# A Flamingo-style block on one Trainium2 core: the mLSTM's causal selection on GpSimd replaced by a term that a matmul adds to the exponents

## The chip, the cores and the metric

The kernel is one program on one core of a Trainium2 chip. Its time is the device time of one execution, in microseconds (us), and the number to predict is the median of several runs. The engines are called PE (TensorE, the matmul engine; PEld is its loading of weights), DVE (VectorE), ACT (ScalarE), POOL (GpSimd) and SP (the queue that issues most of the DMAs). They run at the same time and wait for each other by semaphores; each engine works through its own list of instructions in order.

## The reference

Four residual blocks follow each other on `x` of 4 x 256 x 256 (batch, tokens, features): an mLSTM (a recurrent layer in its parallel form) whose keys and values are `ctx`, a feed-forward layer of 1024 with quantised inputs of its GELU, an attention with 16 query heads and 4 key heads of width 128, and a mixture of 8 experts. The change touches the mLSTM alone, which for each of 16 heads of width 16 computes

```python
ltr = jnp.tril(jnp.ones((s, s), dtype=bool))
log_fg = jnp.where(ltr, fg_mat[:, :, 1:, 1:], -jnp.inf)
log_D = log_fg + jnp.transpose(ig, (0, 1, 3, 2))
max_log_D = jnp.max(log_D, axis=-1, keepdims=True)
D = jnp.exp(log_D - max_log_D)
qk = jnp.einsum('bhsd,bhtd->bhst', qh, kh) / jnp.sqrt(jnp.asarray(dh, q.dtype))
C = qk * D
normalizer = jnp.maximum(jnp.abs(C.sum(-1, keepdims=True)), jnp.exp(-max_log_D))
Cn = C / (normalizer + EPS)
h = jnp.einsum('bhst,bhtd->bhsd', Cn, vh)
```

A key that comes later than the query has the weight 0, because its exponent is minus infinity.

## The kernel before, in words

The program is a row of blocks with a barrier between them: a first layer norm (`first_layernorm`), the gates and their running sums (`mlstm_rows`), then `mlstm_and_ffn`, in which the mLSTM and the feed-forward layer run together, then the attention (`gqa_attention`) and the experts (`experts`). No planner sets the order: each engine's list is written out by hand.

`mlstm_and_ffn` goes through six steps k = 0 to 5. In step k the engines work on the heads of batch k (k below 4), on the first half of the feed-forward layer of batch k-1, and on the second half of that of batch k-2. The heads of a batch are done in four units u = 0 to 3: a unit is one block of 128 queries (`blk`) against the same 128 keys, for 8 of the 16 heads. Keys stand on the partitions and queries on the free axis. What the second block of queries needs of the first block of keys comes from a state of 16 x 17 per head (`state`, `carry`), so that every unit is a triangle.

A unit passes these stations:

- PE, `decay` (lines 691 to 705): the exponents of 8 heads x 128 x 128 in two banks of PSUM (`b_eps`). Per bank one matmul of 512 columns (`Gr` as weights, `selr` moving, 32 rows deep) and four of 128 columns (`selr` as weights, `Mr` moving, 32 rows deep).
- ACT, `exponential` (line 471): one activation of 128 x 1024 from `b_eps` into `b_E`.
- POOL, `mask` (line 427): an in-place `affine_select` of 128 x 1024, which writes 0 where the key is later than the query.
- PE, `scores` (line 716): `kT` times `Qm`, two matmuls of 512 columns, 64 rows deep, into `b_sps`. Being of float32, each stands as two in the trace.
- DVE, `product` (line 545): `b_C` = `b_sps` x `b_E`. It waits for `scores_done` and for `masked`.
- PE, `values` (line 729): eight matmuls of 17 columns with `b_C` as 128 x 128 weights, into `b_pvps`; 16 in the trace.

PE's list for step k is in `body` (line 790): decay 0, scores 0, state, decay 1, scores 1, values 0, decay 2, scores 2, values 1, carry, decay 3, scores 3, values 2, the feed-forward layer's first matmuls (`up`, line 773), values 3. The second matmuls of the feed-forward layer (`down`, line 785) are spread between the units from step 2 on, and the transposes of its layer norms (`turn`, line 759) stand before scores 3 and values 2.

POOL's list (line 431) has, beside the four masks of a step, a copy of `kT`, the inverse roots of the head norm (`rsqrt_heads`, line 422, twice) and of the layer norm (`rsqrt_ln`), and a scaling after the rounding (line 459).

Of the kernel before, what the change touches and what calls it, by code (L numbers as in the profile page):

```python
# [8 lines left out]
F32R = mybir.dt.float32r  # L9
# [5 lines left out]
P = 128  # L15
# [10 lines left out]
HALF = P // M_DH  # L26
# [34 lines left out]
C_TRI = C_ONES + P  # L61
# [146 lines left out]

def mlstm_rows(nc, zps, gates_done, gate_b, sel, const, cols, hi, low, selr, ident, loads, meanwhile):

# [8 lines left out]
    with ExitStack() as st:  # L219
        m = Memory(nc, st)  # L220
# [7 lines left out]
        dup = m.sb("a_dup", [P, 2, S_LEN])  # L228
        ones = m.sb("a_ones", [P, S_LEN])
        ex = m.sb("a_ex", [P, 4, P])  # L230
        cps = m.ps("a_cps", 1)
# [3 lines left out]
        ones_done = m.sem("a_ones_done")  # L235
# [5 lines left out]
        with nc.Block() as block:  # L241
# [23 lines left out]
            def _(dve):  # L265
# [3 lines left out]
                dve.tensor_scalar(z[:, :], zps[:, 0, 0:S_LEN], gate_b[:, 0:1], None, ALU.add).then_inc(z_done, 1)  # L269
                dve.memset(ones[:, :], 1.0).then_inc(ones_done, 1)  # L270
                dve.tensor_copy(selr[:, :], sel[:, :])

                dve.wait_ge(z_done, 1)
# [3 lines left out]
                dve.wait_ge(row_step, 1)  # L277
                dve.wait_ge(ones_done, 1)
                dve.tensor_tensor_scan(F[:, :], ones[:, :], logf[:, :], 0.0, ALU.mult, ALU.add).then_inc(row_step, 1)
# [24 lines left out]

def mlstm_and_ffn(nc, X, lnT, ctx, ctxT, cols, hi, low, selr, scale_row, const, ident, w1, w2, gains, lnT2, sc,
                  angle, arg_ready, w1_ready, w2_ready, ctx_ready, meanwhile, a):
# [12 lines left out]
    UNITS = TPB * HH  # L319
    QTR = FC // 4  # L320
    TAIL = 8
    with ExitStack() as st:
        m = Memory(nc, st)
# [46 lines left out]
        exp_done = m.sem("b_exp_done")  # L370
        masked = m.sem("b_masked")
        prod_done = m.sem("b_prod_done")
# [33 lines left out]
        with nc.Block() as block:  # L406
# [3 lines left out]
            def _(pool):  # L410
# [13 lines left out]

                def mask(b, u):
                    pool.wait_ge(exp_done, UNITS * b + u + 1)
                    pool.affine_select(out=E[:, u % 2, :, :], in_=E[:, u % 2, :, :], compare_op=ALU.is_ge,
                                       fill=0.0, base=0, pattern=[[0, HALF], [1, P]],
                                       channel_multiplier=-1).then_inc(masked, 1)

                for k in range(B + 2):
                    heads, ffn, rest = k < B, 1 <= k <= B, k >= 2
                    if heads:

                        wait_for(pool, scores_done, UNITS * k)
                        pool.tensor_scalar(kT[:, :, :], ctxT[:, :, k * S_LEN:(k + 1) * S_LEN], 1.0, 1.0,
                                           ALU.mult, ALU.mult).then_inc(k_ready, 1)
                        mask(k, 0)
                    if ffn:
# [3 lines left out]
                        rsqrt_heads(k - 1, 0)  # L443
                    if heads:
                        mask(k, 1)
                    if ffn:
                        rsqrt_heads(k - 1, 1)
                    if heads:
                        mask(k, 2)
                    if ffn:  # L450
                        rsqrt_ln(k - 1, 0)
                    if rest:
                        rsqrt_ln(k - 2, 1)
                    if heads:
                        mask(k, 3)
                    if ffn:
# [52 lines left out]
            def _(dve):  # L509
# [29 lines left out]
                def product(b, u):  # L539

                    dve.wait_ge(scores_done, UNITS * b + u + 1)
                    dve.wait_ge(masked, UNITS * b + u + 1)
                    if u >= 2:
                        dve.wait_ge(pv_done, UNITS * b + u - 1)
                    dve.tensor_tensor(C[:, u % 2, :, :].rearrange("p (a h) s -> p a (h s)", a=2), sps[:, :, :],
                                      E[:, u % 2, :, :].rearrange("p (a h) s -> p a (h s)", a=2),
                                      ALU.mult).then_inc(prod_done, 1)
# [142 lines left out]
            def _(pe):  # L690
                def decay(b, u):
# [4 lines left out]
                    wait_for(pe, exp_done, UNITS * b + u)  # L696
                    for half in range(2):
                        pe.matmul(eps_[:, half, :], Gr[:, b * S_LEN + blk * P:b * S_LEN + (blk + 1) * P],
                                  selr[:, (hh * 2 + half) * 512:(hh * 2 + half + 1) * 512], start=True, stop=False)
                        for n in range(4):  # L700
# [1198 lines left out]
def flamingo(nc, t, out):  # L1899

    with ExitStack() as stack:
# [56 lines left out]
        with ExitStack() as lstm:  # L1958
# [9 lines left out]
            angle_step = m.sem("angle_step")  # L1968
            rows = lstm.enter_context(ExitStack())
            sel = Memory(nc, rows).sb("sel", [32, M_HEADS * P])  # L1970
            ctx_in = m.sem("ctx_in")
# [72 lines left out]
            def angles_beside_norm(dve):  # L2044
                dve.wait_ge(const_in, 16)
                for n in range(6):
# [3 lines left out]
                            gates_of_x, angles_beside_norm)  # L2050
            mlstm_rows(nc, zps, gates_done, gate_b, sel, const, cols, hi, low, selr, ident,
                       [(bias_in, 16), (sel_in, 16), (const_in, 16)], loads_beside_rows)
            rows.close()
            mlstm_and_ffn(nc, X, lnT, ctx, ctxT, cols, hi, low, selr, scale_row, const, ident, w1, w2, gains,
                          lnT2, sc, angle, (angle_step, 18), (w1_in, 16), (w2_in, 16), (ctx_in, 16), loads_beside_heads,
# [80 lines left out]
```

## Time and profile before

| | us |
|---|---|
| median of 3 runs | 819.93 |
| lowest and highest run | 817.95, 824.48 |
| the profiled execution | 820.14 |
| its span, first to last instruction | 818.4 |
| mean granted clock of PE | 0.926 of full |

| engine | busy us | share | instructions |
|---|---|---|---|
| PE | 725.0 | 89% | 3696 |
| PEld | 546.7 | 67% | 3696 |
| DVE | 540.2 | 66% | 1256 |
| ACT | 362.9 | 44% | 734 |
| POOL | 299.3 | 37% | 438 |

The busy time of an engine says how long it had an instruction in work, not how fast it was. PE has a clock that the chip grants at full (2.4 GHz, shown as 1.0) or at half (1.2 GHz, shown as 0.5), and the page shows it in tenths for 40 equal slices. `mlstm_and_ffn` lies between 33 and 236 us of the span, and the part of it that has heads between 34 and 192 us.

### The profile page before, as it was taken

Reading aid. Unit: us, or ns where it says so; the run is one execution under the profiler, and the core shown is the slowest. Engines: PE = TensorE matmul, PEld = TensorE weight load, DVE = VectorE, ACT = ScalarE, POOL = GpSimd, SP = SyncE. Lnnn points to the kernel's source line nnn. Section 1 sums busy time; section 2 is a strip of 40 time slices with the busy share of each in tenths; the row PEclk is TensorE's granted clock in tenths of the full one; section 3 lists DMA queues with packets and bytes.
Section 4 is the critical chain, followed back from the end, with each engine's and each line's share of the span. In section 5 each row is a group of like instructions: output and inputs, shape, how many; then the busy total and the mean of one; then the engine's idle time right before and its main releaser. Section 6 shows DMA issues by size and latency. Waiting matters only on the chain. (4 is left out here: it accounts for less than half of the span.)

```text
span 818.4 us, 10982 instructions
## 1 busy us (share of the span) xinstructions
PE 725.0 (89%) x3696; PEld 546.7 (67%) x3696; DVE 540.2 (66%) x1256; ACT 362.9 (44%) x734; POOL 299.3 (37%) x438
## 2 busy tenths in 40 slices
PE   3499999997567899999999998999998999679996
PEld 2287877776443578775787775778766888536664
DVE  5535476764458788886988867889859887413332
ACT  1312132323215676664766665666656566311110
POOL 1012443344247343471454633445615443201111
PEclk9555699999789999999999999999999999879999
DMA  7720000000039970000000000000011035060000
GB/s 202 275 85 1 1 0 2 1 1 0 1 118 338 324 275 1 1 2 14 0 15 13 1 2 14 1 14 14 1 61 43 14 133 191 13 207 17 11 19 9
DMA packets 22454, 49.77 MB, mean 61 GB/s; under 512 B 3152, under 2 KB 13778, under 8 KB 21728
## 3 DMA queue, kind: packets, MB, share of 16 engines
q1 hardware_dynamic: 20320, 45.60, 16.8%
q0 software_dynamic: 1360, 3.21, 1.1%
q8 instruction: 30, 0.49, 0.2%
q10 hardware_dynamic: 720, 0.27, 0.2%
q14 instruction: 24, 0.20, 0.1%
HBM read 45.87 MB, written 20.88 MB: 82 GB/s over the span
## 5 line engine op out<-in xcount | busy, mean ns | idle before, releaser
L1077 POOL TENSOR_SCALAR c_probs<-c_probs,c_inv 128x512 f32<-128x512 f32 x128 | 88.6, 692 | 231.7 <-DVE c_inv L1240 231.0
L1129 ACT ACTIVATE c_probs<-c_sps,c_bias,c_scale 128x512 f32<-128x512 f32 x128 | 99.5, 777 | 113.2 <-DVE c_bias L1235 112.4
L1228 DVE TENSOR_REDUCE c_nmax<-c_sps 128x1 f32<-128x512 f32 x128 | 87.8, 686 | 43.7 <-PE c_sps L1423 42.6
L1447 PE MATMUL c_ops<-c_PTh,c_Vh 128*128 128x256 f32 x256 | 90.5, 354 | 3.1 <-DVE c_PTl L1245 1.5
L1363 PE MATMUL c_pps<-later,c_kvT 128*128 128x512 f32 x180 | 87.7, 611 | 5.9 <-DMA c_kvT<-in_ctxT 3.6
L1245 DVE TENSOR_TENSOR c_PTl<-c_tps,c_PTh 128x512 fp32r<-128x512 f32 x128 | 87.5, 683 | 7.1 <-ACT c_PTh L1134 7.1
L1432 PE MATMUL c_tps<-const,c_probs 128*128 128x128 f32 x512 | 76.8, 272 | 0.0
L1134 ACT ACTIVATE c_PTh<-c_tps 128x512 fp32r<-128x512 f32 x128 | 75.5, 590 | 2.9 <-PE c_tps L1432 2.6
L1460 PE MATMUL c_wps<-wo,c_attnT 128*128 128x256 f32 x256 | 75.4, 380 | 0.0
L1423 PE MATMUL c_sps<-c_KTh,c_qTh 128*128 128x512 f32 x128 | 68.6, 536 | 6.3 <-DVE c_qTl L1252 3.5
L1447 PE MATMUL c_ops<-c_PTh,c_Vl 128*128 128x256 f32 x256 | 72.1, 282 | 0.0
L1447 PE MATMUL c_ops<-c_PTl,c_Vh 128*128 128x256 f32 x256 | 72.0, 281 | 0.0
L1447 PEld LDWEIGHTS c_ops<-c_PTh,c_Vh 128*128 128x128 f32 x256 | 48.2, 188 | 25.6 <-DVE c_PTl L1245 11.8
L1432 PEld LDWEIGHTS c_tps<-const,c_probs 128*128 128x128 f32 x512 | 59.6, 140 | 3.3 <-issue 2.1
L1363 PEld LDWEIGHTS c_pps<-later,c_kvT 128*128 128x128 f32 x180 | 34.7, 195 | 33.4 <-issue 29.9
L1447 PEld LDWEIGHTS c_ops<-c_PTl,c_Vh 128*128 128x128 f32 x256 | 48.3, 189 | 11.5 <-issue 8.9
L1050 POOL TENSOR_TENSOR c_rn<-c_ve,const 128x4 f32<-128x4 f32 x48 | 50.2, 1047 | 4.0
L471 ACT ACTIVATE b_E<-b_eps 128x1024 f32<-128x1024 f32 x16 | 16.4, 1023 | 78.2 <-PE b_eps L702 78.2
L1423 PE MATMUL c_sps<-c_KTh,c_qTl 128*128 128x512 f32 x128 | 50.8, 397 | 0.0
L1423 PE MATMUL c_sps<-c_KTl,c_qTh 128*128 128x512 f32 x128 | 50.5, 395 | 0.0
L1447 PEld LDWEIGHTS c_ops<-c_PTh,c_Vl 128*128 128x128 f32 x256 | 48.2, 188 | 0.0
L1893 POOL DMA_INDIRECT out<-g_ys,g_xs x15 | 14.8, 985 | 84.8 <-DVE g_ys L1869 84.8
(247 smaller groups left out, 1535.7 us busy)
## 6 DMA issues: line engine op xcount, KB each, us to landing
sorted_x<-in_empty SPq DMA_DIRECT2D x1, 16416.0 KB, 54.0
shared<-in_gate SPq DMA_DIRECT2D x8, 512.0 KB, 54.3
later<-in_up SPq DMA_DIRECT2D x8, 512.0 KB, 4.2
last<-in_down SPq DMA_DIRECT2D x8, 512.0 KB, 8.2
g_xs<-sorted_x SPq DMA_DIRECT2D x15, 256.5 KB, 3.7
later<-in_wqT SPq DMA_DIRECT2D x1, 2048.0 KB, 9.0
wo<-in_woT SPq DMA_DIRECT2D x1, 2048.0 KB, 14.2
X<-in_x SPq DMA_DIRECT2D x2, 512.0 KB, 5.8
```

Source lines behind the costliest of these rows:

```text
L471: act.activation(E[:, u % 2, :, :].rearrange("p (a h) s -> p a (h s)", a=2), eps_[:, :, :], ACT.Exp).then_inc(exp_done, 1)
L1050: pool.tensor_tensor(rn[:, r, :], ve[:, r, :], const[:, C_NEGHALF:C_NEGHALF + REP], ALU.pow).then_inc(rn_done, 1)
L1077: pool.tensor_scalar(probs[:, i % 3, :], probs[:, i % 3, :], inv[:, i:i + 1], 1.0, ALU.mult, ALU.mult).then_inc(normed, 1)
L1129: act.activation(probs[:, i % 3, :], sps[:, i % 2, :], ACT.Exp, bias=bias[:, i:i + 1], scale=scale[:, i:i + 1], accum_out=total[:, i:i + 1 ...
L1134: act.activation(PTh[:, i // 2 % 2, :, i % 2, :], tps[:, i % 2, :].rearrange("p (k s) -> p k s", k=KT_TILES), ACT.Copy).then_inc(pt_high, 1)
L1228: dve.tensor_reduce(nmax[:, i:i + 1], sps[:, i % 2, :], AX.X, ALU.max, negate=True).then_inc(max_done, 1)
L1245: dve.tensor_tensor(PTl[:, i // 2 % 2, :, i % 2, :], tps[:, i % 2, :].rearrange("p (k s) -> p k s", k=KT_TILES), high, ALU.subtract).then_ ...
L1363: last = pe.matmul(proj_bank(r, early), kvT[:, c, tok * P:(tok + 1) * P], w, start=(c == 0), stop=(c == DC - 1))
L1423: last = pe.matmul(sps[:, i % 2, :], q[:, n, i % REP, :], k[:, kv, :], start=(j == 0), stop=(j == 2))
L1432: last = pe.transpose(tps[:, i % 2, k * P:(k + 1) * P], probs[:, i % 3, k * P:(k + 1) * P], ident)
L1447: last = pe.matmul(ops[:, 0, 0:2 * P], v[:, k, kv * HD:(kv + 1) * HD], pt[:, pair % 2, k, :, :].rearrange("p h s -> p (h s)"), start=(k == ...
L1460: last = pe.matmul(wps[:, 0, 0:D], attnT[:, h % 4, :], wo[:, h, :], start=(h == 0), stop=(h == HEADS - 1))
```

## The change

The selection on POOL goes, with its semaphore, and `product` waits for the exponential in its place. In `mlstm_rows` DVE builds two new tiles of 128 x 128 once: `later_keys`, which is 0 where the key is not later than the query and -1e30 where it is, and `identr`, the identity; both are float32r. In `decay` a matmul of 512 columns with `identr` as weights and `later_keys` repeated four times as the moving operand now starts each bank of `b_eps`, so that the exponential of a later key is 0.

```diff
@@ mlstm_rows
         ones = m.sb("a_ones", [P, S_LEN])
+        tri = m.sb("a_tri", [P, P])
...
                 dve.memset(ones[:, :], 1.0).then_inc(ones_done, 1)
+                dve.tensor_tensor(tri[:, :], const[:, C_TRI:C_TRI + P], ident, ALU.add).then_inc(ones_done, 1)
                 dve.tensor_copy(selr[:, :], sel[:, :])
+                dve.tensor_copy(identr[:, :], ident)
+                dve.wait_ge(ones_done, 2)
+                dve.tensor_scalar(later_keys[:, :], tri[:, :], -1.0, 1.0e30, ALU.add, ALU.mult)
...
-                dve.wait_ge(ones_done, 1)
+                dve.wait_ge(ones_done, 2)
@@ mlstm_and_ffn
-                def mask(b, u):
-                    pool.wait_ge(exp_done, UNITS * b + u + 1)
-                    pool.affine_select(out=E[:, u % 2, :, :], in_=E[:, u % 2, :, :], compare_op=ALU.is_ge,
-                                       fill=0.0, base=0, pattern=[[0, HALF], [1, P]],
-                                       channel_multiplier=-1).then_inc(masked, 1)
...
                     dve.wait_ge(scores_done, UNITS * b + u + 1)
-                    dve.wait_ge(masked, UNITS * b + u + 1)
+                    dve.wait_ge(exp_done, UNITS * b + u + 1)
...
                     for half in range(2):
+                        pe.matmul(eps_[:, half, :].rearrange("p (n s) -> p n s", n=4), identr[:, :],
+                                  later_keys[:, :].unsqueeze(1).to_broadcast([P, 4, P]), start=True, stop=False)
                         pe.matmul(eps_[:, half, :], Gr[:, b * S_LEN + blk * P:b * S_LEN + (blk + 1) * P],
-                                  selr[:, (hh * 2 + half) * 512:(hh * 2 + half + 1) * 512], start=True, stop=False)
+                                  selr[:, (hh * 2 + half) * 512:(hh * 2 + half + 1) * 512], start=False, stop=False)
```

The four calls of `mask` in POOL's list (`mask(k, 0)` to `mask(k, 3)`) go with it.

On PE, this is decay and scores of the first unit of step 0, and the state after them, in the changed kernel; its line 691 is line 698 of before, 695 is 702, 709 is 716 and 732 is 739.

```order
L689 MATMUL b_eps<-later_keys,identr 128x512
L691 MATMUL b_eps<-selr,b_Gr 128x512
L695 MATMUL b_eps<-b_Mr,selr 128x128 x4
L689 MATMUL b_eps<-later_keys,identr 128x512
L691 MATMUL b_eps<-selr,b_Gr 128x512
L695 MATMUL b_eps<-b_Mr,selr 128x128 x4
L709 MATMUL b_sps<-b_Qm,b_kT 128x512 x2
L732 MATMUL b_stps<-b_V,b_KU 128x136 x2
```

The two rows of line 689 are new, in each of the 16 units; nothing else on PE has moved.

On POOL, this is step 1 of `mlstm_and_ffn` before (`b_kT` is the copy of the keys, `b_hve` and `b_rs` are the inverse roots of the head norm, `f_lve` and `f_rstd` those of the layer norm):

```order
L436 TENSOR_SCALAR b_kT<-shared 128x512 [waits b_scores_done]
L427 AFFINE_SELECT b_E<-b_E 128x1024 [waits b_exp_done]
L441 TENSOR_SCALAR b_hve<-b_vsum 128x32 [waits b_var_done]
L422 TENSOR_TENSOR b_rs<-b_hve,const 128x16 [waits b_hve_done]
L427 AFFINE_SELECT b_E<-b_E 128x1024 [waits b_exp_done]
L422 TENSOR_TENSOR b_rs<-b_hve,const 128x16 [waits b_hve_done]
L427 AFFINE_SELECT b_E<-b_E 128x1024 [waits b_exp_done]
L414 TENSOR_SCALAR f_lve<-f_mv 128x2 [waits f_mv_done0]
L417 TENSOR_TENSOR f_rstd<-f_lve,const 128x2 [waits f_lve_done0]
L427 AFFINE_SELECT b_E<-b_E 128x1024 [waits b_exp_done]
```

and the same step in the changed kernel:

```order
L434 TENSOR_SCALAR b_kT<-shared 128x512 [waits b_scores_done]
L438 TENSOR_SCALAR b_hve<-b_vsum 128x32 [waits b_var_done]
L426 TENSOR_TENSOR b_rs<-b_hve,const 128x16 [waits b_hve_done] x2
L418 TENSOR_SCALAR f_lve<-f_mv 128x2 [waits f_mv_done0]
L421 TENSOR_TENSOR f_rstd<-f_lve,const 128x2 [waits f_lve_done0]
```

The four selections are gone, and the inverse roots of the head norm follow each other with nothing between them.

## Rows read from the trace of the kernel before

**Rows 1.** The page, slices: PE's clock in tenths, 40 equal slices of the span.

```profile
span 818.4 us, 10982 instructions
PEclk9555699999789999999999999999999999879999
```

**Rows 2.** Busy time by stretch: PE (x), PEld, DVE, ACT, POOL, then clock, DMA, GB/s.

```profile
34.50:72.50 38.00, 38.00 (x140) 30.12 (x140) 13.71 (x22) 4.09 (x4) 4.96 (x5) 0.50 0.30 108
72.50:78.80 6.30, 6.30 (x20) 4.22 (x20) 4.61 (x10) 2.30 (x3) 1.09 (x1) 0.50 0.00 0
78.80:82.20 3.40, 3.40 (x23) 2.48 (x23) 1.61 (x4) 1.02 (x1) 2.21 (x2) 0.99 0.00 0
82.20:95.90 13.70, 13.70 (x56) 11.58 (x55) 8.49 (x16) 1.02 (x1) 7.52 (x6) 0.50 0.00 0
...
112.90:116.40 3.50, 3.50 (x9) 1.48 (x8) 3.26 (x8) 0.78 (x1) 1.09 (x1) 0.51 0.00 0
...
140.30:143.70 3.40, 3.40 (x9) 2.71 (x9) 0.94 (x2) 0.00 (x0) 0.00 (x0) 0.50 0.00 0
...
153.90:157.30 3.40, 3.40 (x9) 1.41 (x7) 3.19 (x7) 0.15 (x1) 1.09 (x1) 0.51 0.00 0
...
181.20:184.60 3.40, 3.40 (x11) 2.77 (x11) 0.00 (x0) 0.55 (x1) 0.00 (x0) 0.51 0.00 0
```

**Rows 3.** POOL's line 427 (ns min/median/max), then waits from 34 to 192 us.

```profile
L427 POOL TENSOR_SCALAR_AFFINE_SELECT b_E<-b_E x16: 1091/1093/1403, 38.4 to 177.5; 128x1024 f32<-128x1024 f32 x16
...
DVE b_C L545 <- POOL b_E L427: 34.4, 9, 5.9
...
PE f_fps L759 <- DVE f_ln L622: 2.4, 2, 1.6
```

**Rows 4.** PE in order of time, a unit of batch 0: start, us, instruction.

```profile
48.72 0.79 PE L698 MATMUL b_eps<-selr,b_Gr 32*128 32x512 f32 x1
49.31 0.94 PE L702 MATMUL b_eps<-b_Mr,selr 32*128 32x128 f32 x4
50.06 0.73 PE L698 MATMUL b_eps<-selr,b_Gr 32*128 32x512 f32 x1
50.59 0.94 PE L702 MATMUL b_eps<-b_Mr,selr 32*128 32x128 f32 x4
51.47 2.08 PE L716 MATMUL b_sps<-b_Qm,b_kT 64*128 64x512 f32 x4
...
53.47 3.59 PE L729 MATMUL b_pvps<-b_V,b_C 128*128 128x17 f32 x16
```

**Rows 5.** The same of a unit of batch 2.

```profile
125.70 0.50 PE L698 MATMUL b_eps<-selr,b_Gr 32*128 32x512 f32 x1
126.04 0.55 PE L702 MATMUL b_eps<-b_Mr,selr 32*128 32x128 f32 x4
126.44 0.45 PE L698 MATMUL b_eps<-selr,b_Gr 32*128 32x512 f32 x1
126.73 0.55 PE L702 MATMUL b_eps<-b_Mr,selr 32*128 32x128 f32 x4
127.21 1.13 PE L716 MATMUL b_sps<-b_Qm,b_kT 64*128 64x512 f32 x4
```

**Rows 6.** PE in the attention: two neighbouring float32r matmuls, 128 rows by 512 columns.

```profile
304.71 0.40 PE L1423 MATMUL c_sps<-c_KTl,c_qTh 128*128 128x512 f32 x1
304.95 0.40 PE L1423 MATMUL c_sps<-c_KTh,c_qTl 128*128 128x512 f32 x1
```

**Rows 7.** DVE in order of time: one instruction during and one without a selection.

```profile
88.19 1.46 DVE L601 TENSOR_TENSOR b_hn<-b_hn,scale_row 128x512 f32<-128x512 f32 x1
...
127.27 0.69 DVE L601 TENSOR_TENSOR b_hn<-b_hn,scale_row 128x512 f32<-128x512 f32 x1
```

**Rows 8.** DVE in order of time in `mlstm_rows`: a wait, and a 128 x 128 instruction.

```profile
26.64 0.43 DVE L275 SCALAR_TENSOR_TENSOR a_logf<-a_z,a_soft 128x256 f32<-128x256 f32 x1 [1.39 <-ACT a_soft L258]
...
29.90 0.28 DVE L292 TENSOR_TENSOR a_ex<-a_g,a_M 128x128 f32<-128x128 f32 x1
```

More of the change, by code:

```diff
@@ L206, in _, with mlstm_rows @@
                                    ACT.Copy).then_inc(stored, 1)
-def mlstm_rows(nc, zps, gates_done, gate_b, sel, const, cols, hi, low, selr, ident, loads, meanwhile):
+def mlstm_rows(nc, zps, gates_done, gate_b, sel, const, cols, hi, low, selr, later_keys, identr, ident, loads, meanwhile):
     with ExitStack() as st:
@@ L302, in _, with mlstm_and_ffn @@
                                       ALU.mult)
-def mlstm_and_ffn(nc, X, lnT, ctx, ctxT, cols, hi, low, selr, scale_row, const, ident, w1, w2, gains, lnT2, sc,
+def mlstm_and_ffn(nc, X, lnT, ctx, ctxT, cols, hi, low, selr, later_keys, identr, scale_row, const, ident, w1, w2, gains, lnT2, sc,
                   angle, arg_ready, w1_ready, w2_ready, ctx_ready, meanwhile, a):
@@ L370, in mlstm_and_ffn @@
         exp_done = m.sem("b_exp_done")
-        masked = m.sem("b_masked")
         prod_done = m.sem("b_prod_done")
@@ L437, in _ @@
                                            ALU.mult, ALU.mult).then_inc(k_ready, 1)
-                        mask(k, 0)
                     if ffn:
@@ L443, in _ @@
                         rsqrt_heads(k - 1, 0)
-                    if heads:
-                        mask(k, 1)
                     if ffn:
                         rsqrt_heads(k - 1, 1)
-                    if heads:
-                        mask(k, 2)
                     if ffn:
@@ L453, in _ @@
                         rsqrt_ln(k - 2, 1)
-                    if heads:
-                        mask(k, 3)
                     if ffn:
@@ L1969, in flamingo @@
             rows = lstm.enter_context(ExitStack())
+            later_keys = m.sb("later_keys", [P, P], F32R)
+            identr = m.sb("identr", [P, P], F32R)
             sel = Memory(nc, rows).sb("sel", [32, M_HEADS * P])
@@ L2050, in flamingo @@
                             gates_of_x, angles_beside_norm)
-            mlstm_rows(nc, zps, gates_done, gate_b, sel, const, cols, hi, low, selr, ident,
+            mlstm_rows(nc, zps, gates_done, gate_b, sel, const, cols, hi, low, selr, later_keys, identr, ident,
                        [(bias_in, 16), (sel_in, 16), (const_in, 16)], loads_beside_rows)
             rows.close()
-            mlstm_and_ffn(nc, X, lnT, ctx, ctxT, cols, hi, low, selr, scale_row, const, ident, w1, w2, gains,
+            mlstm_and_ffn(nc, X, lnT, ctx, ctxT, cols, hi, low, selr, later_keys, identr, scale_row, const, ident, w1, w2, gains,
                           lnT2, sc, angle, (angle_step, 18), (w1_in, 16), (w2_in, 16), (ctx_in, 16), loads_beside_heads,
```

## The prediction, made before the changed kernel ran

> **What bounds the kernel now.** I read the page's slices first, to see where PE is slow; then the busy time by stretch; then who waited for whom; and last PE's instructions in order of time. The page shows PE's clock at full nearly everywhere but in the second to fifth slices, 20 to 102 us, where it reads 5 and then 6 [rows 1]. That is where the changed code begins. By stretch, PE is busy for 38.00 of the 38.00 us between 34.5 and 72.5, at a clock of 0.50, and it stays full and at 0.50 until 78.8 and again from 82.2 to 95.9 [rows 2]. So through batch 0 and most of batch 1 PE is the bound, at half its clock: 38.0 + 6.3 + 13.7 = 58 us. Later there are four short stretches at 0.5 of 3.4 to 3.5 us, 13.7 us in all [rows 2].
>
> The waits are where the profile could mislead. The selection costs POOL 16 x 1.09 us, and DVE waited for it 34.4 us in nine places [rows 3], the largest wait of the stage. But DVE's wait costs only what somebody waits for DVE. PE never waits for the product: after decay of a unit it has scores and values of others to do, and of PE's waits in this stage the only ones with DVE's later work behind them are two before the transposes of a layer norm, 2.4 us together, the longer one 1.6 [rows 3]. The chain exponential, selection, product is shorter than PE's own list.
>
> **What the change removes.** The 16 selections. Of DVE's 34.4 us of waiting nearly all comes back to DVE, and I count it as nothing, because PE's list covers it; if that cover were gone, one selection with its two hand-overs, some 1.2 us per unit, would be the price. There is a second effect on DVE: an instruction of two inputs that takes 0.69 us alone took 1.46 us while a selection ran [rows 7]. That is gone too, and the instruction ahead of the transposes is among those that gain. Together with the inverse roots, which no longer stand behind a selection, this and PE's own lateness (below) take away the 2.4 us of waits before the transposes: **-2.4 us**.
>
> **What it adds off the path.** Three DVE instructions of 128 x 128 in `mlstm_rows`. The nearest row took 0.28 us [rows 8], so 3 x 0.28 = 0.8 us, and a hand-over between two of them. They stand ahead of the instruction that waited 1.39 us for ACT [rows 8], which covers them: 0. If the cover failed, 0.8 us would be the bound.
>
> **What it adds on the path.** Two matmuls of 512 columns per unit, 32 in all, on the engine that is full. What one costs there is the distance of starts, not its duration. At half clock the existing matmul of 512 columns takes 49.31 - 48.72 = 0.59 and 50.59 - 50.06 = 0.53 us from its start to the next [rows 4]; at full clock 126.04 - 125.70 = 0.34 and 126.73 - 126.44 = 0.29 us [rows 5]. Those are 32 rows deep and the new one is 128 deep; a float32r matmul of 128 rows in the attention was followed by the next after 0.24 us [rows 6], so the depth adds nothing. I take 0.56 at half clock and 0.31 at full. The bounds are 0.24 at full clock (all weight loads hidden) and the full durations 0.79 and 0.50 (nothing overlaps). As the clock stands in the trace before, all four units of batch 0 and two of batch 1 run at half: 12 x 0.56 + 20 x 0.31 = 12.9 us. With nothing else changed that is 12.9 - 2.4 = +10.5 us.
>
> **What it may change in the clock.** Decay and scores together last 53.47 - 48.72 = 4.75 us at half clock; the decay alone 51.47 - 48.72 = 2.75 against 127.21 - 125.70 = 1.51 us at full [rows 4, 5]. So work at half clock takes 1.82 times as long, and each microsecond of it that runs at full clock instead gives back 0.45 us. What raises the clock? In the order of PE's list, it rose at 78.8 us just after scores and state, at 95.9 just after the carry, and after each of the four short stretches just after the feed-forward matmuls: matmuls 64 or 128 rows deep with 136 to 512 columns. It did not rise in batch 0, where there is the 32-row decay, and the values, whose 17 columns stand against a weight load of 128 [rows 2, 4]. It fell at 82.2 and at 112.9, 140.3, 153.9 and 181.2 after waits, 32-row decay or values. So PE being busy is not what counts; deep matmuls with many columns are. The new matmul is of that kind: 128 deep, 512 columns, twice in every decay. With it, decay and scores hold more of such work than the stretch ahead of the rise at 78.8.
>
> Here the Trainium skill says otherwise. Its page "TensorE: Matmul & The Clock Gate", section "What's actually happening", has the full clock follow from how busy the PE has been, a sustained busy stretch being enough. The trace does not agree: 38.00 us of 38.00 busy, and a clock of 0.50 throughout. By that rule extra matmuls on an engine already full could not move the clock, and the time would be that of the first rival below.
>
> How much of the 58 us turns? In batch 0, the four values of 3.59 us [rows 4] are 14.4 us that should stay slow, or turn the clock down again, and the first decay with its scores, 4.75 us, passes before anything rises: 19 of 38 us stay slow and 19 turn. In batch 1, of 20 us one set of values and some of a decay stay, and 16 turn. Together 35 us, which give back 35 x 0.45 = **-15.7 us**. Of the four short stretches the two at 112.9 and 153.9 follow a batch's first decay, which now has its deep matmuls; I take these two as gone: 6.9 x 0.45 = **-3.1 us**. The new matmuls then cost a little less, with four units at half clock in place of six: 8 x 0.56 + 24 x 0.31 = **+11.9 us**.
>
> **The sum** is 11.9 - 2.4 - 15.7 - 3.1 = -9.3 us against the profiled execution's 820.1, whose span is 818.4 with 1.7 around it. It stands 0.2 above the median of the runs shown, 819.9, so the same sum holds for the median: about **811 us**.
>
> **The rivals.**
>
> 1. *The clock stays as it is* (slower). The identity's zeros, or float32r, might not count, or the matmuls might still be too thin between values. For it: batch 0 holds scores, 2.0 us of 64-row work in each unit [rows 4], and did not rise. Against it: the stretch ahead of 78.8 has no more than these and a state. The point from which it decides is PE's clock between 40 and 72 us: at 0.50 throughout, this rival holds. Time 820.1 + 10.5 = 831; with the full durations, 12 x 0.79 + 20 x 0.50 - 2.4 = +17.1, 837. Chance 0.20. It is also the case that the rule of the Trainium skill above gives.
> 2. *The clock turns only in batch 1.* Batch 0 stays at 0.50, the 16 us of batch 1 turn: 8 x 0.56 + 24 x 0.31 = 11.9, less 2.4, less 16 x 0.45 = 7.2, gives +2.3, 822 us, and with one or two short stretches gone 819 to 822. For it: the one rise of before in decay and scores was in batch 1. Chance 0.15.
> 3. *Everything turns.* All 58 and 13.7 us go: 32 x 0.31 = 9.9, less 2.4, less 71.7 x 0.45 = 32.3, gives -24.8, 795 us. Against it: the values, which remain. Chance 0.05. That the selection itself had bounded the stage, with PE waiting on the product by way of DVE, would end in the same place; no row of PE's waits speaks for it.
>
> My forecast has 0.60, with a range of its own from 803 to 817, since where the rises fall among the units may shift by one or two units of 4.75 us, each worth 2.1 us, and the three runs of before spread over 6.5 us themselves.
>
> **Range and chances.** From 802 to 831: it leaves out the third rival, the upper half of the first and a thin tail of the forecast, 0.19 together. A change of less than 1% (8.2 us) can hardly be told from none here. Faster by more than that, under 811.7: 0.36 of the forecast's 0.60 and the third rival, 0.41. Within it: 0.24 of the forecast, 0.12 of the second rival and 0.02 of the first, 0.38. Slower by over 1%: 0.18 and 0.03, 0.21.
>
> **What would show it.** PE's clock by stretch: at 1.0 in parts of the 34 to 72 us of before, with rises after decay and scores, right; 0.50 until 78 us, the first rival. Distances between starts around the new matmul: 0.5 to 0.6 us at half clock, 0.3 at full; 0.8 or 0.5 would mean the weights' loads or the repeated operand cost more. DVE's product should start right after exponential or scores, and PE should still not wait for it; a wait of PE's values on `b_C` would mean that, at full clock, DVE's or ACT's chain has become the next bound, and then part of the -15.7 is not had. The instruction that waited 1.39 us in `mlstm_rows` should wait some 0.6 us. No PE wait before the transposes: the -2.4 is right. From the attention on everything should be as before, only shifted.

## The result

The changed kernel takes 830.4 us (median of 4 runs, 828.9 to 834.9) against 819.7 for the kernel before: 1.013 times as long, 95% interval 1.007 to 1.019. That is slower, where 811 was forecast; 831 stood at the end of the range and was the first rival's time. Its profiled execution took 828.9 us with a span of 827.1. Every ratio in this document leaves out executions over 1.5% above the fastest of their kernel, because executions of one program differ in PE's clock; by that e9's ratio stands on 8 of 12 executions, e11's on 2 of 6 and e16's on 4 of 6, and e10 has none.

Busy time by stretch of the changed kernel (columns as in [rows 2]):

```profile
31.90:61.90 30.00, 29.98 (x97) 21.53 (x98) 9.27 (x13) 3.07 (x3) 0.00 (x0) 0.50 0.38 137
61.90:68.80 6.90, 6.90 (x49) 5.41 (x47) 3.27 (x6) 1.02 (x1) 0.62 (x1) 0.99 0.01 2
68.80:99.40 30.60, 30.60 (x102) 22.14 (x102) 15.47 (x32) 4.22 (x5) 7.67 (x5) 0.50 0.00 0
...
116.50:123.30 6.80, 6.80 (x20) 4.84 (x20) 4.60 (x12) 2.84 (x3) 0.00 (x0) 0.50 0.00 0
...
160.90:164.30 3.40, 3.40 (x8) 2.31 (x8) 3.00 (x7) 1.16 (x2) 0.00 (x0) 0.51 0.00 0
```

PE is as full as before, and its clock is no better: 70.8 us at half, where [rows 2] add up to 71.7. Batch 0 stays at 0.50 until the carry at its end, in spite of the deep matmuls in every decay.

PE in order of time (start, us, instruction), a unit at half clock and one at full, to be held against [rows 4] and [rows 5]:

```profile
49.04 0.77 PE L689 MATMUL b_eps<-later_keys,identr 128*128 128x512 f32 x1
49.75 0.79 PE L691 MATMUL b_eps<-selr,b_Gr 32*128 32x512 f32 x1
50.34 0.94 PE L695 MATMUL b_eps<-b_Mr,selr 32*128 32x128 f32 x4
51.22 0.80 PE L689 MATMUL b_eps<-later_keys,identr 128*128 128x512 f32 x1
51.94 0.79 PE L691 MATMUL b_eps<-selr,b_Gr 32*128 32x512 f32 x1
52.53 0.94 PE L695 MATMUL b_eps<-b_Mr,selr 32*128 32x128 f32 x4
53.41 2.08 PE L709 MATMUL b_sps<-b_Qm,b_kT 64*128 64x512 f32 x4
...
62.21 0.48 PE L689 MATMUL b_eps<-later_keys,identr 128*128 128x512 f32 x1
...
64.69 1.13 PE L709 MATMUL b_sps<-b_Qm,b_kT 64*128 64x512 f32 x4
```

A decay takes 53.41 - 49.04 = 4.37 us at half clock and 64.69 - 62.21 = 2.48 at full, against 2.75 and 1.50 (the median of those at full clock). So a unit pays 1.63 us at half clock and 0.98 at full; the forecast had 1.12 and 0.62. The distance of starts from a new matmul to the next is 0.71 to 0.72 us, and its neighbours suffer too (all at half clock): the four 128-column matmuls of a bank need 51.22 - 50.34 = 0.88 us up to the next new one, where 50.06 - 49.31 = 0.75 stood before.

The waits between 34 and 192 us: DVE's before the product, and the only ones of PE (in total, times, longest):

```profile
DVE b_C L536 <- PE b_sps L709: 50.6, 16, 7.5
PE b_eps L689 <- DVE b_Mr L507: 1.6, 2, 0.8
```

DVE's product no longer waits for POOL, but for PE, and longer than the 34.4 us of [rows 3]. PE's waits before the transposes are gone.

Where the 8.7 us of span went: the first decay starts at 31.9 instead of 34.5 (-2.6). From there to the end of the last values of batch 3 it takes 166.9 us instead of 157.4 (+9.5); the rest takes 628.3 instead of 626.5 (+1.8), in code that the change leaves alone. Within the +9.5, the 16 decays are 52.5 us instead of 31.8 (+20.7), and the work around them 114.4 instead of 125.6 (-11.2).

The -2.6 arises ahead of the changed code, in the matmuls for the gates. Here they are, first in the kernel before and then in the changed one, both at a clock of 1.00:

```profile
16.59 3.64 PE L2012 MATMUL a_zps<-shared,gate_w 128*32 128x256 f32 x32 [1.93 <-DMA shared<-in_ctxT]
16.05 1.93 PE L2007 MATMUL a_zps<-shared,gate_w 128*32 128x256 f32 x32 [1.93 <-DMA shared<-in_ctxT]
```

Why the same 32 took 1.93 us and not 3.64 is not shown. The changed kernel took 1.93 again in its second profile, but 3.64 with extra matmuls (e16_rand_after), so I count the -2.6 as no gain of the change.

### The profile page after: what moved, and what is told of

Its sections match the earlier page's. It is cut to its first block and busy times, and to the rows that moved or that the text cites. A ratio compares the mean times of both kernels' runs of the same rounds, so it can differ in the third digit from the quotient of the medians.

```text
span 827.1 us, 11032 instructions
## 1 busy us (share of the span) xinstructions
PE 736.6 (89%) x3728; PEld 551.0 (67%) x3728; DVE 537.0 (65%) x1259; ACT 363.3 (44%) x734; POOL 283.0 (34%) x422
## 5 line engine op out<-in xcount | busy, mean ns | idle before, releaser
L1440 PEld LDWEIGHTS c_ops<-c_PTh,c_Vh 128*128 128x128 f32 x256 | 48.2, 188 | 25.6 <-DVE c_PTl L1238 11.9
L462 ACT ACTIVATE b_E<-b_eps 128x1024 f32<-128x1024 f32 x16 | 16.4, 1024 | 100.8 <-PE b_eps L695 100.8
L536 DVE TENSOR_TENSOR b_C<-b_sps,b_E 128x1024 f32<-128x1024 f32 x16 | 19.6, 1225 | 50.6 <-PE b_sps L709 50.6
```

The costliest lines, as they stand in the source:

```text
L1440: last = pe.matmul(ops[:, 0, 0:2 * P], v[:, k, kv * HD:(kv + 1) * HD], pt[:, pair % 2, k, :, :].rearrange("p h s -> p (h s)"), start=(k == ...
```

## The experiments

All times are medians beside runs of the kernel before on the same chip, whose median was 819.1 for e1 to e4, 822.6 for e5 to e8, then 819.2 (e9 to e11), 819.4 (e12 to e14) and 818.1 (e15 and e16). The last three columns are of one profiled execution each, whose time stands in front of them; e6's was the longest of its five. "Half" is its time at half clock from the first decay to the last values, added up over the stretches.

| run | us | ratio to before, 95% | profiled, us | a decay at half, full clock | half, us |
|---|---|---|---|---|---|
| kernel before | 819.7 | | 820.1 | 2.75, 1.50 | 71.7 |
| changed kernel | 830.4 | 1.007 to 1.019 | 828.9 | 4.37, 2.48 | 70.8 |
| e1_neither | 815.5 | 0.992 to 1.000 | 815.6 | 2.75, 1.50 | 64.0 |
| e2_both | 827.3 | 1.008 to 1.015 | 826.2 | 4.38, 2.48 | 60.7 |
| e3_bf16 | 822.5 | 1.001 to 1.007 | 821.2 | 4.02, 2.27 | 54.7 |
| e4_pair | 825.4 | 1.004 to 1.012 | 821.6 | 3.90, 2.14 | 58.3 |
| e5_after_again | 832.1 | 1.005 to 1.022 | 832.0 | 4.38, 2.48 | 71.0 |
| e6_shallow | 829.7 | 1.003 to 1.017 | 835.5 | 3.60, 1.96 | 88.8 |
| e7_bf16_pair | 830.5 | 1.005 to 1.019 | 828.3 | 3.70, 2.02 | 65.4 |
| e8_fill | 817.3 | 0.993 to 1.001 | 820.7 | -, 1.49 | 37.4 |
| e9_fill_before | 826.9 | 1.001 to 1.009 | 829.4 | 2.75, 1.49 | 67.6 |
| e10_fill_after | 830.0 | none | 825.1 | 4.58, 2.49 | 55.3 |
| e11_fill_bfpair | 820.9 | 0.981 to 0.997 | 823.5 | 3.73, 2.02 | 47.7 |
| e12_rand | 827.1 | 1.005 to 1.016 | 827.2 | 2.75, 1.50 | 65.0 |
| e13_zeros | 827.9 | 1.008 to 1.018 | 826.8 | 2.75, 1.50 | 68.2 |
| e14_rand_pair | 813.1 | 0.992 to 0.999 | 812.9 | -, 2.14 | 30.6 |
| e15_warm_pair | 815.2 | 0.991 to 0.999 | 815.6 | 3.88, 2.14 | 51.1 |
| e16_rand_after | 808.2 | 0.983 to 0.991 | 808.5 | -, 2.49 | 10.2 |

A dash means that no decay ran at half clock from end to end.

### What is the removal worth, and what the addition?

**e1_neither**: the changed kernel without the added matmuls. It leaves the selection out altogether, so later keys count like the others; its time is of use, its values are not.

```diff
-                                   eps_[:, :, :], ACT.Exp).then_inc(exp_done, 1)
+                                   eps_[:, :, :], ACT.Exp, scale=0.0).then_inc(exp_done, 1)
...
-                        pe.matmul(eps_[:, half, :].rearrange("p (n s) -> p n s", n=4), identr[:, :],
-                                  later_keys[:, :].unsqueeze(1).to_broadcast([P, 4, P]), start=True, stop=False)
                         pe.matmul(eps_[:, half, :], Gr[:, b * S_LEN + blk * P:b * S_LEN + (blk + 1) * P],
-                                  selr[:, (hh * 2 + half) * 512:(hh * 2 + half + 1) * 512], start=False, stop=False)
+                                  selr[:, (hh * 2 + half) * 512:(hh * 2 + half + 1) * 512], start=True, stop=False)
```

> No selection at all: neither POOL's nor the added matmuls; the exponential is taken with scale 0, so that every weight is 1 and nothing overflows, and keys later than the query count like the others. This is the removal alone. Theory 1 (PE's list is the bound, and the selection was hidden behind it): only the 2.4 us of waits before the transposes can go, so 817 to 820 us. Theory 2 (the selection stood on the path by way of DVE, and its removal is worth about 1.2 us per unit): 800 to 806 us. PE's clock in batch 0 stays at 0.50 under both.

**e2_both**: the changed kernel with POOL's four `mask` calls put back, and `product` waiting for `masked`.

```diff
+                def mask(b, u):
...
+                        mask(k, 0)
...
-                    dve.wait_ge(exp_done, UNITS * b + u + 1)
+                    dve.wait_ge(masked, UNITS * b + u + 1)
```

> The added matmuls and POOL's selection together; the product waits for the selection as before. This is the addition alone. Theory 1 (the price is PE's: 1.63 us per unit at half clock, 0.97 at full, whatever POOL does): 829 to 834 us, at most 3 us above the changed kernel. Theory 2 (part of the 10 us is a cost of the removal, by work that now collides): 823 to 827 us.

The removal gives 3.6 us, near the 2.4 that were worked out, and the second theory of e1 is out. The addition alone costs 8.2 us, with the same dear decays as in the changed kernel: most of the loss is PE's, whatever POOL does. But 827.3 lies between the ranges of the two theories of e2. The two effects, +8.2 and -3.6, add up to +4.6, and the changed kernel lost 10.7 us in its first runs and 9.5 in its second. So 5 to 6 us belong to neither alone.

The clock accounts for them in size: the changed kernel was at half clock for 10 us longer than e2_both, which is worth 10 x 0.45 = 4.5 us. Why it was is open, for PE's list is the same in both, instruction by instruction. The same holds for e1_neither and the kernel before. The first stretches of e1_neither:

```profile
33.70:39.70 6.00, 5.96 (x18) 3.89 (x18) 2.99 (x6) 1.02 (x1) 0.00 (x0) 0.50 0.87 349
39.70:43.10 3.40, 3.40 (x23) 2.46 (x22) 2.35 (x4) 1.02 (x1) 0.00 (x0) 1.00 1.06 363
43.10:56.80 13.70, 13.70 (x57) 11.83 (x56) 3.96 (x5) 1.02 (x1) 0.00 (x0) 0.50 0.18 56
```

and two of e2_both:

```profile
69.90:80.10 10.20, 10.20 (x35) 7.38 (x35) 6.64 (x16) 2.17 (x3) 1.09 (x1) 0.50 0.01 2
80.10:87.00 6.90, 6.90 (x40) 4.78 (x39) 2.66 (x5) 1.02 (x1) 5.31 (x4) 0.99 0.00 0
```

e1_neither rose at 39.7 us, after one decay, scores and state without a single new matmul ahead of it; the kernel before did the same instructions from 34.48 to 40.44 and stayed at 0.50. e2_both rose at 80.1, where the changed kernel stayed at 0.50 until 99.4. What stands in PE's list is not all that decides.

### What makes the added matmul dear?

**e3_bf16** and **e4_pair**:

```diff
-            later_keys = m.sb("later_keys", [P, P], F32R)
-            identr = m.sb("identr", [P, P], F32R)
+            later_keys = m.sb("later_keys", [P, P], BF16)
+            identr = m.sb("identr", [P, P], BF16)
```

> The changed kernel with the identity and the tile of -1e30 in bfloat16 instead of float32r. If the new matmul is dear because its weights are of float32r (0.72 us from its start to the next at half clock, 0.42 at full, against 0.53 and 0.29 of the existing ones): 0.2 us less per matmul at half clock and 0.1 at full, so 824 to 827 us. If it is dear because a 128-row matmul stands between 32-row ones: no change, 829 to 831 us, the same distances of starts.

```diff
                     for half in range(2):
                         pe.matmul(eps_[:, half, :].rearrange("p (n s) -> p n s", n=4), identr[:, :],
                                   later_keys[:, :].unsqueeze(1).to_broadcast([P, 4, P]), start=True, stop=False)
+                    for half in range(2):
                         pe.matmul(eps_[:, half, :], Gr[:, b * S_LEN + blk * P:b * S_LEN + (blk + 1) * P],
```

> The changed kernel with the two identity matmuls of a unit next to each other, ahead of both banks' other matmuls, so that 128-row and 32-row matmuls alternate half as often. If the alternation is what is dear (0.19 us going in and 0.13 coming out at half clock, about half of that at full): 16 x 0.15 to 0.3 us less, 826 to 828 us. If each 128-row float32r matmul costs its 0.72 or 0.42 us wherever it stands: 829 to 831 us.

**e5_after_again** is the changed kernel once more.

> The changed kernel once more, on the chip of the three others of this group, to compare them with. 828 to 832 us. By a unit's decay it should again show 4.4 us at half clock and 2.5 at full.

**e6_shallow** is e2_both with the added matmul cut to 32 rows (its term is then incomplete, which POOL's selection covers):

```diff
-                        pe.matmul(eps_[:, half, :].rearrange("p (n s) -> p n s", n=4), identr[:, :],
-                                  later_keys[:, :].unsqueeze(1).to_broadcast([P, 4, P]), start=True, stop=False)
+                        pe.matmul(eps_[:, half, :].rearrange("p (n s) -> p n s", n=4), identr[0:32, :],
+                                  later_keys[0:32, :].unsqueeze(1).to_broadcast([32, 4, P]), start=True, stop=False)
```

> POOL's selection is kept, and the added matmul uses the first 32 rows of the identity and of the tile of -1e30 only, so it is 32 rows deep like its neighbours and of the same 512 columns and type. If depth makes the price by the alternation with 32-row matmuls: a decay falls from 4.4 to 3.8 or 3.9 us at half clock (2.75 plus two times 0.53 to 0.56) and from 2.5 to 2.1 at full. If any added matmul costs its 0.8 us: 4.4 as before. In the time: 4 to 6 us less than the deep one by price (about 822 to 825 us), unless the deep work had been raising the clock, in which case its time stays at 826 to 830 us.

**e7_bf16_pair** is e3 and e4 together.

> The changed kernel with bfloat16 tiles and the two identity matmuls of a unit next to each other: both savings at once. If they are separate costs (weights' load 0.18 us per matmul at half clock; alternation 0.24): a decay of 3.5 us at half clock and 2.0 at full, 819 to 822 us. If they are the same cost, seen twice: 3.9 and 2.14, as with the pair alone, 823 to 826 us.

PE in order of time, a unit of e6_shallow at half clock:

```profile
72.85 0.79 PE L703 MATMUL b_eps<-later_keys,identr 32*128 32x512 f32 x1
73.44 0.62 PE L705 MATMUL b_eps<-selr,b_Gr 32*128 32x512 f32 x1
73.87 0.94 PE L709 MATMUL b_eps<-b_Mr,selr 32*128 32x128 f32 x4
74.62 0.73 PE L703 MATMUL b_eps<-later_keys,identr 32*128 32x512 f32 x1
```

and of e4_pair:

```profile
33.68 1.22 PE L689 MATMUL b_eps<-later_keys,identr 128*128 128x512 f32 x2 [2.26 <-DVE b_Mr L507]
34.83 0.79 PE L692 MATMUL b_eps<-selr,b_Gr 32*128 32x512 f32 x1
```

A 32-row matmul of 512 columns adds 0.43 us to a decay at half clock ((3.60 - 2.75) / 2); a 128-row one adds 0.82 standing alone and 0.58 in a pair, near the 0.56 that the prediction had taken. So the depth costs 0.39 us per matmul at half clock where 128-row and 32-row matmuls alternate. Standing in a pair saves 0.24 of it, (4.38 - 3.90) / 2, and 0.17 at full. That this is the switch between depths is not shown apart from a rival: a pair also has the same weights twice in a row. Bfloat16 saves 0.18 and 0.10, and both savings together 0.34 and 0.23; they overlap in part.

The times do not follow these prices. e3 and e4 came out below what either of their theories gave. e6_shallow's decays are the cheapest of the five, yet it takes 829.7 us. In its profiled execution, the longest of five at 835.5 us, the clock was at half for 71.6 us on end:

```profile
44.90:116.50 71.60, 71.60 (x256) 57.34 (x256) 25.81 (x46) 9.17 (x10) 15.00 (x13) 0.50 0.02 5
```

829.7 is the second branch of its expectation, in which the deep matmuls had been raising the clock. That speaks for it, but one profile does not show it: e7_bf16_pair, expected at 819 to 826, took 830.5 with cheap decays, all the deep matmuls, and 65 us at half. What the change costs is thus a price and a course of the clock, and the second moves the time by as many us as the differences between these variants.

### Can the clock be moved?

**e8_fill** puts matmuls into the kernel before whose result nobody reads: 11 in `mlstm_rows`, 2 ahead of the first decay and 2 behind each of six values.

```diff
+                def filler(n):
+                    for _ in range(n):
+                        pe.matmul(fps[:, 0, :].rearrange("p (c s) -> p c s", c=DC), const[:, C_IDENT:C_IDENT + P],
+                                  lnT[:, :, 0:S_LEN], start=True, stop=True)
...
                         values(k, 0)
+                        if k < 2:
+                            filler(2)
```

> The kernel before (selection on POOL, nothing added to decay) with matmuls whose result nobody reads, 128 deep and 512 columns, float32: 11 while PE would wait in mlstm_rows, 2 before the first decay, and 2 behind each values of batch 0 and the first two of batch 1. Those behind values cost PE about 1.1 us each pair at full clock and 2.1 at half. Theory: the clock follows how densely deep matmuls with many columns stand in PE's list, and values and 32-row decays dilute them; so this should hold the clock at 1.0 through most of batches 0 and 1, which gives back up to 0.45 x 58 = 26 us for 6 x 1.1 = 6.4 us: 800 to 812 us. If the clock is not governed by that, it stays at 0.50 until 70 us or more: 828 to 836 us.

The clock rose as expected (37 us at half instead of 72), but the time, expected at 800 to 812 us, was 817.3 and 0.3% below the kernel before, which the noise covers: at full clock one of these float32 matmuls took 0.94 us and not 0.55, and the first decay started 2.2 us later than before, behind those in `mlstm_rows`.

**e9_fill_before** (in the kernel before), **e10_fill_after** (in the changed kernel) and **e11_fill_bfpair** (in e7_bf16_pair) use a cheaper one, 24 in `mlstm_rows` and 31 later, 27 of these ahead of decays:

```diff
+FILLS = {(0, 0): 4, (0, 1): 1, (0, 2): 4, (0, 3): 2, (1, 0): 4, (1, 1): 1, (1, 2): 4, (1, 3): 1, (2, 0): 3, (3, 0): 3}
...
+                    dve.memset(wide[:, :], 1.0)
...
+                def filler(dst, n):
+                    for _ in range(n):
+                        pe.matmul(dst[:, 0, :], wide[:, 0:P], wide[:, :], start=True, stop=True)
...
+                    wait_for(pe, exp_done, UNITS * b + u)
+                    filler(eps_, FILLS.get((b, u), 0))
```

> The kernel before, selection on POOL, with bfloat16 matmuls of 128 rows by 512 columns whose result nobody reads: 24 while PE would wait in mlstm_rows, and 30 in mlstm_and_ffn (4 in one place between values, the others ahead of decays: 4, 1, 4, 2 in batch 0, 4, 1, 4, 1 in batch 1, 3 each ahead of batches 2 and 3, the last two where PE waits anyway). One should take 0.25 us at full clock. Theory (the clock follows how densely deep matmuls with many columns stand in PE's list): clock 1.0 for most of 34 to 90 us, which gives back up to 26 us for about 20 x 0.25 = 5 us on the path: 802 to 810 us. If density is not what counts: 0.50 until 70 us or more, and 828 to 835 us.

> The changed kernel with the same extra matmuls. If the whole loss of the change is what its matmuls cost PE (0.98 us per unit at full clock), and the clock is now full in both, it is 16 x 0.98 = 15.7 us behind the kernel before with the same extra matmuls, less the waits that its freedom from POOL's selection saves (0 to 4 us): 12 to 16 us slower than that one. If the loss had lain in the clock's course, the two are within 5 us of each other.

> The changed kernel with bfloat16 tiles, the two identity matmuls of a unit next to each other, and the same extra matmuls: the cheapest form of the change, 0.52 us per unit at full clock. 8 us behind the kernel before with the extra matmuls, less 0 to 4 us of waits: 4 to 8 us slower than that one. If at full clock POOL's selection has become the bound instead, it is equal or faster.

In its profiled execution e9 was at 0.50 from the first decay until 101.5 us, but for 40.0 to 43.5 and 60.5 to 63.9, and its median was 826.9 us where 802 to 810 were expected, so its theory was wrong as it stood. Its 24 matmuls in `mlstm_rows` were over 2.5 us before the next work, and the clock was down at 29.8, ahead of the decays. e10 (808 to 844 us) and e11 (805 to 826) are too scattered to compare; the fastest execution of each had a mean clock of 0.96, the others 0.92 to 0.95.

**e12_rand** and **e13_zeros**: e9 with `wide` in float32r and with 30 in `mlstm_rows`; the tile holds part of x, or the identity and zeros.

> As e9_fill_before (the kernel before with 30 matmuls in PE's list of the stage whose result nobody reads, and now 30 ahead of it), but the tile that they multiply is float32r and holds part of x, in place of bfloat16 ones. If what is multiplied, or its type, counts for the clock: 1.0 for most of 34 to 90 us and 800 to 812 us. If neither counts: a course as in e9_fill_before, with 0.50 for most of 44 to 60 and 64 to 101 us, and 820 to 828 us.

> As e12_rand, but the tile is the identity followed by zeros, the kind of data that the change's own matmul has, in float32r. If zeros do not count for the clock: like e9_fill_before, 0.50 for most of 44 to 101 us and 820 to 828 us, while e12_rand has it at 1.0. If the type is what counts: like e12_rand.

**e14_rand_pair**, **e15_warm_pair** (only the first four of `FILLS`, and the 30) and **e16_rand_after**: the same tile as e12, in e4_pair, in e4_pair, and in the changed kernel as it is.

> The change with its two identity matmuls of a unit next to each other (0.64 to 0.74 us per unit at full clock), with the extra matmuls of e12_rand. If these hold the clock at 1.0, it is 16 x 0.69 = 11 us behind e12_rand less 0 to 4 us of waits for POOL's selection: 7 to 11 us slower than e12_rand.

> The change with its two identity matmuls of a unit next to each other, and of the extra matmuls only the 30 while PE would wait in mlstm_rows and the 4 ahead of the first decay. If the identity matmuls, once they stand in pairs, hold a clock that is already up: 1.0 until the values of batch 0, and in parts after, 811 to 818 us. If they need the other 26 extra matmuls for it: a course like e4_pair's after 45 us, and 819 to 824 us.

> The changed kernel as it is (identity matmuls apart) with all the extra matmuls of e12_rand and e14_rand_pair. If it is the standing in pairs that keeps the clock up in e14_rand_pair (813 us), this one falls back to 0.50 for most of 44 to 100 us and takes 828 to 836 us. If it is the deep matmuls however they stand: half-clock stretches as in e14_rand_pair and, by the dearer decay (16 x 0.3 us), 816 to 820 us.

Busy time by stretch of e12_rand:

```profile
32.40:40.90 8.50, 8.23 (x46) 5.48 (x46) 5.85 (x11) 2.68 (x3) 2.66 (x3) 1.00 0.95 341
40.90:58.00 17.10, 17.10 (x63) 13.78 (x63) 5.07 (x6) 1.02 (x1) 1.46 (x2) 0.50 0.28 88
58.00:61.30 3.30, 3.30 (x24) 2.37 (x22) 0.00 (x0) 1.02 (x1) 0.89 (x1) 1.00 0.00 0
61.30:98.90 37.60, 37.60 (x133) 29.15 (x132) 18.57 (x37) 4.23 (x5) 11.30 (x10) 0.50 0.00 0
```

and of e16_rand_after:

```profile
33.80:97.30 63.50, 63.32 (x367) 47.57 (x367) 37.71 (x69) 15.35 (x19) 12.04 (x12) 1.00 0.20 70
97.30:104.10 6.80, 6.80 (x18) 4.28 (x17) 4.15 (x11) 2.38 (x3) 0.00 (x0) 0.50 0.00 0
```

The kernel before and e13_zeros ahead of and into the decays:

```profile
24.40:34.40 10.00, 1.12 (x4) 0.72 (x4) 7.28 (x22) 5.24 (x7) 0.62 (x1) 0.50 0.96 324
24.00:40.60 16.60, 14.58 (x74) 10.26 (x73) 11.96 (x29) 7.31 (x9) 2.42 (x3) 1.00 0.96 344
```

e12 and e13 have the same course, so what is multiplied does not matter here. And zeros count: with them in the 30 matmuls PE was at 1.00 until 40.6 us, where the kernel before had fallen at 24.4. Both begin the decays at full clock and lose it at 41 us. In time both are slower than the kernel before, by 1.1 and 1.3%: the extra matmuls alone do not pay.

e16 has the same extra matmuls and the change's own two per unit, and keeps full clock from 33.8 to 97.3 us, through both batches in which the kernel before was at half. It takes 808.2 us (805.5 to 828.2), 1.3% less than the kernel before (0.983 to 0.991), though its decays at full clock are 0.9 to 1.1 us dearer each, and its median is below that of both kernels. No branch of its expectation had that. Between e12 and e16 the selection on POOL goes as well; that alone did little for the clock in e1_neither (64 us at half instead of 72), but no run has the extra matmuls without selection and without the change's own.

e14, expected slower than e12, is 14 us faster. e15, with 34 extra matmuls ahead of and at the first decay and none after, begins at full clock, loses it at 43.1 us, has it again from 53.3 to 60.1 and is then at half until 90.8: entering at full is not enough to keep it. It is still 0.1 to 0.9% faster than the kernel before. And e16 against e14 rejects the pairing as the reason: apart, the deep matmuls do no worse than in pairs.

## Why the prediction was wrong

**The bound and the removal** were right. PE's list is the bound and POOL's selection was hidden (e1_neither); the waits before the transposes went, as did 0.5 us of waits for `b_Mr` at the starts of batches, which the prediction had not listed, together -2.9 us for -2.4. DVE's instruction of line 592 (601 before) took 0.69 us each time, as read from [rows 7].

**The DVE instructions** in `mlstm_rows` took 0.23, 0.21 and 0.21 us and left 0.92 of the 1.39 us of waiting for ACT, so they cost nothing.

**The price** was the first step to fail, by its size. "The depth adds nothing" was read from two neighbouring float32r matmuls that are both 128 rows deep [rows 6]. The new one stands between 32-row matmuls, for which no row existed. The term of 11.9 us was, with the changed kernel's clock (6 decays at half, 1 in part, 9 at full), 6.5 x 1.63 + 9.5 x 0.98 = 19.9 us. The upper bound, the full durations of 0.79 and 0.50 per matmul, was what they cost: 0.82 and 0.49.

**The clock** was the second and larger one. 15.7 + 3.1 = 18.8 us were to come back. Half-clock time in work other than decays fell from some 55 to some 42 us, which gives back about 6 us; some 2 of the 11.2 us around the decays stay unexplained. 8 us more on the price and 13 less from the clock make 21 us, which covers the 19 between the forecast and the median.

What failed is the step from "with it, decay and scores hold more of such work than the stretch ahead of the rise at 78.8" to a rise after each of them. In batch 0 PE did three decays with their scores at 0.50, and the clock rose only after the carry, at 61.9; in batch 1 again only after the carry, at 99.4. The runs bear out part of the idea behind it, that deep matmuls with many columns count: PE kept full clock with the most of them (e16_rand_after), and the longest stretch at half is in the variant with shallow ones (e6_shallow). They also show that it is not a rule to forecast from: with equal lists of PE, e1_neither rose in batch 0 where the kernel before did not, and e2_both in batch 1 where the changed kernel did not.

Two reasons are argued and not shown. The dearer matmuls made the decay longer, 4.37 us instead of 2.75 for 1024 deep columns, so the deep work stood thinner than counted. And I treated raising and keeping as one: e16, which enters at full, does not fall until 97.3, while e10, the changed kernel with nearly the same extra matmuls (in bfloat16, 24 ahead), entered at half and stayed there until 66.2.

**The rivals.** The first had the right time and the right sign, 831, at 0.20, and the point that it named, a clock of 0.50 between 40 and 72 us, held up to 61.9. But that the time fits is luck: it had the price at 12.9 us, and a dearer price and a slightly better clock gave the same sum. Of its reasons, e13_zeros excludes zeros and float32r, and leaves that the matmuls are too thin between values. The rule of the Trainium skill behind it, in "TensorE: Matmul & The Clock Gate", section "What's actually happening", by which being busy is enough, is not borne out where busy is what the profile counts: e12_rand and e16_rand_after both have PE busy all of the time from 41 to 97 us, at 0.50 for 53 of these 56 us in the one and at 1.00 in the other.

**Open** stays what raises the clock in one kernel and not in another with the same list of PE, why alternating depths costs what it does, why bfloat16 with pairs did not gain what its decays save, and how much of each single ratio is the course of the clock, which differs between executions of one program: most runs of the kernel before from 815 to 825 us had mean clocks from 0.931 down to 0.917. The mean clock is not all of it either: of e4_pair, one execution at 0.946 took 827.8 us and one at 0.943 took 819.3.

## What to carry to other kernels

Work moved onto an engine that is full cost its whole price here, and the largest wait that it removed elsewhere gave almost nothing back; first ask who waits for the waiter. Price an added matmul from a row with the same neighbours, not only the same shape: a 128-row one among 32-row ones costs 0.82 us where a pair costs 0.58 each. And where PE is full at half clock, its clock is worth as much as the instructions. Raised in an idle stretch ahead and followed by deep matmuls through the thin work, even ones whose result nobody reads, it held in e16; the same extra matmuls in the kernel before (e12, e13) lost 1%, so such a thing has to be tried and not assumed.

## What was not expected of the hardware

- Thirty matmuls in an otherwise idle 7.7 us, and 28 more between the thin parts, together with the change's own, went with full clock for 63.5 us on end (e16_rand_after), where PE had been at 0.50 while as busy.
- Zeros count for the clock as random data do: e13_zeros and e12_rand fall and rise within 0.5 us of each other until 99 us.
- Two kinds of float32 matmuls of 512 columns differ: 64 rows deep, the scores take 0.27 us for each of the two parts at full clock (1.06 us for four), 128 rows deep, the extra ones of e8_fill 0.47 (1.89 for four). Their operands differ as well as their depth, so which of it counts is not shown.
- A 128-row matmul alone among 32-row ones costs PE 0.24 us more at half clock and 0.17 at full than one of a pair (e4_pair).
- The same list of matmuls on PE ran with different courses of the clock in two kernels that differ only in the work of other engines (e1_neither and the kernel before, e2_both and the changed kernel), with 8 and 10 us between them at half clock.
